# Twelve routed tiles in a turn of the loop, and a batch's last down product behind the next batch's first up product

**Profile.** How to read it: one execution, slowest core, us unless ns; L and a number is a source line. 1 busy time by engine, 2 the same in 40 slices (tenths; PEclk the granted TensorE clock), 3 DMA queues, 4 the chain that set the end, 5 groups by cost and what they waited for, 6 DMA issues and landing times. The chain is left out here.

```text
span 1429.7 us, 18672 instructions
## 1 busy us (share of the span) xinstructions
PE 1241.0 (87%) x6433; PEld 674.6 (47%) x6434; DVE 928.0 (65%) x1237; ACT 637.6 (45%) x1068; POOL 588.9 (41%) x394
## 2 busy tenths in 40 slices
PE   6876887788676769997988699999999999999998
PEld 3444444544453434446766344444344434444443
DVE  6897998999899976875674666544543353342222
ACT  5768876875889862543443333411130113110000
POOL 0876996997899845247781220002000200000000
PEclk8895997898559989999999799999999999999999
DMA  6010112103031015467554452113100220000000
GB/s 240 19 43 32 60 45 89 54 6 119 1 147 38 12 60 182 147 232 214 179 175 136 133 191 80 62 36 92 56 0 1 59 74 0 1 0 30 1 0 30
DMA packets 42976, 110.04 MB, mean 77 GB/s; under 512 B 6260, under 2 KB 7284, under 8 KB 41624
## 3 DMA queue, kind: packets, MB, share of 16 engines
q1 hardware_dynamic: 34920, 82.09, 16.1%
q0 software_dynamic: 7984, 27.01, 6.7%
HBM read 80.89 MB, written 28.18 MB: 76 GB/s over the span
## 5 line engine op out<-in xcount | busy, mean ns | idle before, releaser
L331 POOL TENSOR_TENSOR s_drive<-s_du,s_b_all 128x1024 f32<-128x1024 f32 x128 | 303.8, 2400 | 72.5 <-DVE s_state L683 36.6
L683 DVE TENSOR_TENSOR_SCAN s_state<-scan_decay,s_drive 128x1024 f32<-128x1024 f32 x128 | 290.8, 2277 | 15.4 <-ACT scan_decay L547 6.8
L809 PE MATMUL scan_turned<-kept_ident,s_state 128*128 128x128 f32 x1024 | 185.3, 323 | 85.4 <-ACT s_sz L532 27.5
L809 PEld LDWEIGHTS scan_turned<-kept_ident,s_state 128*128 128x128 f32 x1024 | 138.2, 166 | 168.6 <-DVE s_state L683 91.9
L2182 DVE SCALAR_TENSOR_TENSOR f_hid<-ffn_u,f_sg 128x512 f32<-128x512 f32 x64 | 44.2, 690 | 222.8 <-PE ffn_u L2331 222.8
L2331 PE MATMUL ffn_g<-f_xt,f_wg 128*128 128x512 f16 x768 | 178.0, 382 | 10.3 <-DVE f_hid L2182 9.1
L2039 ACT ACTIVATE f_sg<-ffn_g 128x512 f32<-128x512 f32 x64 | 38.2, 597 | 310.8 <-PE ffn_g L2331 310.8
L2331 PE MATMUL ffn_u<-f_xt,f_wl 128*128 128x512 f16 x768 | 176.2, 379 | 0.0
L2340 PE MATMUL ffn_out<-f_wo,f_h 128*128 128x512 f16 x768 | 175.6, 379 | 0.0
L1969 POOL TENSOR_TENSOR f_rstd<-f_var_eps,f_half 128x4 f32<-128x4 f32 x7 | 7.2, 1028 | 356.5 <-DVE f_var_eps L2114 356.5
L2331 PEld LDWEIGHTS ffn_g<-f_xt,f_wg 128*128 128x128 f16 x768 | 74.8, 98 | 103.5 <-DVE f_hid L2182 11.7
(11 more groups left out here) (304 smaller groups left out, 1779.8 us busy)
## 6 DMA issues: line engine op xcount, KB each, us to landing
expert_out_scratch<-shared_rest SPq DMA_DIRECT2D x39, 256.0 KB
s_b_all<-b_rows_scratch SPq DMA_DIRECT2D x4, 2048.0 KB, 7.6
s_b_all<-b_rows_scratch SPq DMA_DIRECT2D x4, 1536.0 KB, 7.6
shared_raw<-w_down SPq DMA_DIRECT2D x10, 512.0 KB, 5.5
kept_early<-ctx_t SPq DMA_DIRECT2D x8, 512.0 KB, 5.2
shared_rest<-x SPq DMA_DIRECT2D x4, 1024.0 KB, 6.4
xn_scratch<-shared_xn SPq DMA_DIRECT2D x4, 1024.0 KB, 4.9
m_mix<-w_out POOLq DMA_DIRECT2D x8, 512.0 KB, 7.3
```

The source lines that it names most:

```text
L331: nc.gpsimd.tensor_tensor(drive[:, k % RING], du[b % 2][:, 2 * j:2 * j + 2, :], b_all[:, n, :].unsqueeze(1).broadcast_to([P, 2, L]), ALU.m ...
L683: nc.vector.tensor_tensor_scan(dst, by, add, 0.0, ALU.mult, ALU.add).then_inc(scan_done, 1)
L809: mm = nc.tensor.transpose(dst[:, e * P:(e + 1) * P], src(e), ident[:])
```

**Old kernel.**

| what | value |
|---|---|
| median of 3 runs | 1431.96 us (1431.85 to 1437.88) |
| the profiled execution | 1431.51 us, span 1429.7 us |
| TensorE busy | 1241.0 us (87% of the span) |
| VectorE busy | 928.0 us (65%) |
| ScalarE busy | 637.6 us (45%) |
| GpSimd busy | 588.9 us (41%) |
| TensorE busy from 640 to 765 us, in the routed tiles | 113.26 of 125 us |
| TensorE busy from 1147.8 to 1167.9 us, at the change from batch 1 to batch 2 | 16.58 of 20.10 us |

**Reference program.**

```python
# mixture of experts: each token takes its best two of eight, and a shared one
top_logits, top_idx = jax.lax.top_k(xf @ gate_w, 2)
gates = jnp.sum(one_hot(top_idx, E) * softmax(top_logits)[..., None], axis=1)
h = gelu(jnp.einsum('nd,edh->neh', xf, w1) + b1)
routed = jnp.einsum('ne,ned->nd', gates, jnp.einsum('neh,ehd->ned', h, w2) + b2)
shared = gelu(xf @ shared_w1 + shared_b1) @ shared_w2 + shared_b2
x = x + tanh(g_ffn[0]) * (routed + shared)
# attention: layernorm(x) mixed by softmax(query @ key^T) of the context
x = x + tanh(g_xattn[1]) * x_m
# last feed-forward, W1 and W3 2048x512, W2 512x2048
hidden = fwht(silu(layernorm(x) @ W1.T) * (layernorm(x) @ W3.T))
x = x + tanh(g_ffn[1]) * (hidden @ W2.T)
```

**Change tried.** The routed loop makes three turns of twelve tiles; the expert numbers are still loaded for each four tiles. In the last stage the down product of a batch's tile 15 is issued behind the up products of the next batch's tile 0; VectorE's output of the batch (`out_of`) moves behind its work on that tile; and every entry of `LATER_AT` is one tile later. The number of products and their sizes stay.

```diff
--- before.py
+++ after.py
@@ -992,6 +992,7 @@
     ST = SH // P
     SHARED = B * ST
     USES = DT + 1
+    SPAN = 12
     RANK_USE, TABLE_USE, ROWS_USE = USES * B, USES * B + 1, USES * B + 2
     MIXC = D // 8
     with ExitStack() as stack:
@@ -1129,10 +1130,11 @@
             e = experts(engine, 0, 2) if engine else (None, None)
             body(0, 0, 0, (None, e[0]))
             body(1, 1, 0, (None, e[1]))
-            with eng.Fori(0, (RT - 3) // 4) as i:
-                e = experts(engine, i * 4, 6) if engine else (None,) * 6
-                for k in range(2, 6):
-                    body(i * 4 + k, k % 4, i * 2 + k // 2, (e[k - 2], e[k]))
+            with eng.Fori(0, (RT - 3) // SPAN) as i:
+                for first in range(0, SPAN, 4):
+                    e = experts(engine, i * SPAN + first, 6) if engine else (None,) * 6
+                    for k in range(2, 6):
+                        body(i * SPAN + first + k, k % 4, i * (SPAN // 2) + (first + k) // 2, (e[k - 2], e[k]))
             e = experts(engine, RT - 3, 3) if engine else (None,) * 3
             body(RT - 1, (RT - 1) % 4, (RT - 1) // 2, (e[0], e[2]))
             return e[1:]
@@ -1752,7 +1754,7 @@
 
 
     FIRST_AT = dict(experts=2, norm2=3, qk=3, energy=4, exp=6, xq=6, probT=8, product=10, norm3=11, xT=13)
-    LATER_AT = dict(experts=0, norm2=1, qk=1, energy=2, exp=4, xq=5, probT=7, product=9, norm3=10, xT=12)
+    LATER_AT = dict(experts=1, norm2=2, qk=2, energy=3, exp=5, xq=6, probT=8, product=10, norm3=11, xT=13)
     MIX_UP, MIX_DOWN = {0: (2, 3), 1: (4, 5), 2: (8, 9), 3: (12, 13)}, {1: (6, 7), 2: (10, 11), 3: (14, 15)}
     PROBS = 4096.0
     MIX = WS * float(H) ** -0.5
@@ -2225,6 +2227,8 @@
                     if b == 0 and t + 1 < FT:
                         split(t + 1)
                     tile(t, t % 2, b, b == 0 and t < 2)
+                    if b and t == 0:
+                        out_of(b - 1)
                     if b == 0:
                         mix(MIX_UP.get(t, ()))
                         mix(MIX_DOWN.get(t, ()))
@@ -2242,7 +2246,7 @@
                         if t == at["norm3"]:
                             stats_and_norm(2 * b + 3, b + 1, x3_done, LT * (b + 2))
                         turn_lo(b + 1, two(t, at["xT"]))
-                out_of(b)
+            out_of(B - 1)
 
         @block.tensor
         def _(pe):
@@ -2353,17 +2357,20 @@
                 at_tile = LATER_AT if b else FIRST_AT
                 if b:
                     pe.wait_ge(xT_lo, DT * (b + 1))
-                for t in range(FT + 1):
-                    if t < FT:
-                        tile_up(t, b, first=b == 0 and t == 0)
+                for t in range(FT):
+                    tile_up(t, b, first=b == 0 and t == 0)
                     if b == 0:
                         mix(MIX_UP.get(t, ()))
+                    if t == 0 and b:
+                        if b == 1:
+                            pe.wait_ge(mix_lo, FT)
+                        tile_down(FT - 1, (FT - 1) % 2, b - 1, last=True)
                     if t == 1 and b:
                         pe.wait_ge(out_done, LT * b)
                     if t:
                         if b == 0:
                             pe.wait_ge(mix_lo, t)
-                        tile_down(t - 1, (t - 1) % 2, b, first=t == 1, last=t == FT)
+                        tile_down(t - 1, (t - 1) % 2, b, first=t == 1)
                     if b == 0:
                         mix(MIX_DOWN.get(t, ()))
                     if b + 1 < B:
@@ -2374,6 +2381,7 @@
                         turn_prob(b + 1, two(t, at_tile["probT"]))
                         product(b + 1, two(t, at_tile["product"]))
                         turn_x(XT, 2 * b + 3, b + 1, two(t, at_tile["xT"]))
+            tile_down(FT - 1, (FT - 1) % 2, B - 1, last=True)
 
 
 def layout(a):
```

**Effect.** Change in run time: -0.63%.

The change makes the kernel faster by 0.6%: 1426.04 us (median of 9 runs, 1419.52 to 1430.54) beside 1434.62 us for the kernel before on the same chip (median of 9, 1430.63 to 1439.3). The ratio is 0.9937, 95% interval 0.9912 to 0.9962, which is 9.0 us, between 5.5 and 12.6 us. The profiled execution took 1423.64 us.

A forecast was written before the change was run, and what follows sets the result against it. TensorE was taken to bound both places, so only its idle time could be won: 5 us in the routed loop plus 6 us at the batch changes, 11 us in sum, giving 1421 us, between 1413 and 1429 us.

The forecast's parts named there:

- The sum at the changes of batch: Last stage: TensorE's idle time of 3.55 us at two batch changes and 0.87 at the last shrinks, saving 6 us.
- The part given to the moved down product: Last stage, batch changes: the moved down product fills TensorE's first wait; at the last change, with only that wait, 0.87 us.
- the first wait: Last stage, batch change: TensorE waits for tile 0's hidden values with no down product in between; the moved product fills it.
- The term for the loop: Routed loop: nine waits cost 13.1 us; six turns fewer save 8.7 us if the jump costs it all; 5 us counted.
- The premise that TensorE is busy nine tenths of the time: Routed tiles: TensorE bounds them, busy nine tenths of the time, so only its idle time can be won.
- The lower clock: Behind the first batch change: twelve up products took 4.45 us at a lower granted clock; not counted on.
- The way to the other side: Routed loop: the longer body makes engines wait for code inside the turn, losing about 9 us net; about 1435 us.

**Why the prediction was right.**

The change was forecast to save 11 us; it saved 9.0 (5.5 to 12.6), and its main cause is the one forecast for the last stage: a wait of TensorE at the changes from batch 0 to 1 and from 1 to 2, behind the adding of the experts, went because the chain that prepares the next batch begins a tile later. The two waits in the kernel before, and the two that are left after (timelines of TensorE):

```profile
1015.51 4.45 PE L2331 MATMUL ffn_g<-f_xt,f_wg 128*128 128x512 f16 x12 [2.70 <-DVE f_hid L2182]
...
1167.86 2.76 PE L2331 MATMUL ffn_g<-f_xt,f_wg 128*128 128x512 f16 x12 [2.66 <-DVE f_hid L2182]
```

```profile
1021.36 2.76 PE L2335 MATMUL ffn_g<-f_xt,f_wg 128*128 128x512 f16 x12 [1.03 <-DVE f_hid L2184]
...
1169.33 2.76 PE L2335 MATMUL ffn_g<-f_xt,f_wg 128*128 128x512 f16 x12 [1.00 <-DVE f_hid L2184]
```

Shown: with the table of tile numbers alone made a tile later, and nothing else, the kernel took 1427.30 us beside 1433.43, 6.5 us faster, and waits of 2.70 and 2.66 us were gone from its trace.

**The sum at the changes of batch was right as idle time.** It was said that 3.55 us of idle time at each of two changes and 0.87 at the third would shrink to about 1 us, 1 us and nothing, 6 us in all. The trace after has 1.03, 1.00 and 0 us, 5.9 us less. The 1 us had been given without a sum, but the reasoning behind it held: output, store, load and adding take 20 us from the last down product on, before and after, and the work of TensorE beside them is what changed. In the kernel before that was 16.6 us, in the kernel after 19.0. As a time the 6 us were low: with the changes of batch alone, the routed loop left as it was, the kernel took 1425.36 us beside 1433.43, 9.7 us faster (6.5 to 12.9), while that run's trace has 5.1 us less idle time there. The rest is not shown.

**The part given to the moved down product was not its gain.** It was said that the first wait, 0.86 us, is filled by the down product, and it was. But that product moves the output, and with it the store and the load, one pair of up products later against TensorE's own work. Moved alone, with the chain at its old tiles, it made the kernel 9.9 us slower (1444.34 beside 1433.43 us): 8.57 us of waits at a change where there were 3.56. With the chain a tile later it removes three times 0.86 us and brings back two waits of 1.0, a gain of 0.55 us in the traces; with the routed loop as it was, the waits brought back were 0.80 and 2.03 us, a loss of 0.25. The times can't resolve that either: chain and product together 1425.36 us, chain alone 1427.30, with intervals (6.5 to 12.9 and 3.4 to 9.3 us faster) that overlap widely. The prediction did weigh both effects, and its sum came out; it didn't say that the chain alone would do nearly as well.

**The term for the loop was the mis-sized one.** It was said that nine waits at the heads of the turns cost 13.1 us, that six jumps fewer would save 8.7 us if the jump were all of it, and 5 us were counted. The premise that TensorE is busy nine tenths of the time there was a little high: from 640 to 765 us it is busy for 108.27 of 125 us in the trace before, 87%, and not for the 113.26 given with the profile. The trace after has 10.2 us in nine waits, 2.8 us less. With twelve tiles a turn as the only change the nine waits sum to 10.9 us, and the kernel took 1429.88 us beside 1433.43, 3.7 us faster (1.3 to 6.0), so that 5 us is not excluded as a time, while 8.7 is. Shown to be the larger part of the wait at most of the heads: the loads of expert numbers, which stayed. Twelve tiles a turn with one load of 14 numbers at its head left no wait at the start of a tile in the middle of a turn, where there had been 0.55 to 0.72 us at most loads. In the kernel before the heads after the third wait 0.94 to 1.14 us where no gather is late, 1.03 on the mean of five, and with twelve tiles a turn as the only change the loads in the middle of a turn 0.63 on the mean of five, the one long wait left out; so what a turn costs beside its loads is some 0.4 us, an estimate, and six turns fewer are worth some 2.4. The Trainium skill, in "Advanced Engine Details and Errata", section "Control Flow Timing", gives about 51 ns for an unconditional and 108 ns for a compare-and-branch; the 0.4 us estimated here are more than either, and no run times a jump by itself.

**Part of what the loop wins does not reach the next stage.** From the second routed tile's up products to TensorE's last routed products the kernel after takes 137.4 us (642.96 to 780.35) instead of 139.9 (641.76 to 781.61), 2.5 us less; to the first product of the next stage (786.90, before 786.89) it is only 1.2 us less. In each of the seven traces that first product starts 3.17 or 3.18 us after VectorE starts on its last output of the routed tiles. The timeline of VectorE shows that output, in the kernel before and after:

```profile
783.71 0.69 DVE L1559 SCALAR_TENSOR_TENSOR shared_rest<-shared_rest,moe_out 128x512 f32<-128x512 f32 x1 [1.56 <-DMA expert_out_scratch<-shared_rest]
```

```profile
783.73 0.69 DVE L1561 SCALAR_TENSOR_TENSOR shared_rest<-shared_rest,moe_out 128x512 f32<-128x512 f32 x1 [2.84 <-DMA expert_out_scratch<-shared_rest]
```

It waits for a store to free its buffer, 2.84 us instead of 1.56. Over the routed tiles VectorE's waits for these stores go from 4.0 us in two to 10.9 us in five. After:

```profile
DVE shared_rest L1561 <- PE moe_out L1706: 26.5, 23, 2.5
DVE shared_rest L1561 <- DMA expert_out_scratch<-shared_rest: 10.9, 5, 3.1
```

That the stores take back what the faster loop wins is read from these two traces and not shown. With twelve tiles a turn as the only change the waits for stores were 5.6 us and the last one 1.43, and with 14 loads at the head 9.8 and 1.90. Among the traces with the four-tile loop these waits go from 3.4 to 7.4 us, and the way to the next stage from 143.2 to 145.5 us, where the kernel after has 143.9. No run with a third output buffer was made.

**The lower clock was left out of the sum.** Twelve up products that took 4.45 us behind the first change, instead of 2.76, had been noted and not counted. In the kernel after they take 2.76, worth 1.7 us of the 7.9 between the two profiled executions. It isn't the change's doing for certain: with the last stage changed and the four-tile loop kept, a wait of 2.03 us was followed by twelve products in 4.17 us, while with the loop alone changed waits of 2.31 and 2.48 us were followed by 2.76.

**The way to the other side** was a body three times as long that waits for its code inside the turn, with 1435 us. No wait of that kind shows: the body of twelve tiles stayed as long when all its numbers were loaded at its head, and the waits at the starts of tiles in the middle of a turn were gone.

**What to carry to other kernels.**

When a product is moved into a gap, look at what hangs on its end: here the output, a store, a load and the next batch's work did, and the move alone cost 9.9 us, while starting the user of that chain one tile later brought 6.5 us with a single line. The wait at the head of a loop's turn is not the jump's alone; what the head does (here register loads) has to be priced separately, and it stays when the body is only repeated inside the turn. Before unrolling a loop, see what else sits just below the engine that waits: here the stores of two output buffers came next.

**What the runs showed of the hardware.**

- A wait of TensorE of 2.5 to 3.0 us "for nothing the profile shows" stands once between 675 and 706 us in each trace that loads six numbers for each four tiles: at the head of a turn in the loop of four tiles (2.77 us at 677.59 us in the kernel before), and in the middle of one in the loop of twelve (2.49 us at 705.27 us after). So it doesn't hang on the jump. With one load a turn none stands there; the longest, 2.66 us, is then at the first head, where the other traces have 1.75 to 2.06. What makes that one wait longer than the others was not found out.
- The granted clock falls behind some waits and not behind others of the same length. In the kernel before it was 0.62 over the 4.45 us behind a wait of 2.70 us and stayed full behind one of 2.66; with the last stage alone changed it was 0.82 over the 9.5 us behind a wait of 2.03 us, and with one load a turn 0.82 over the 9.5 us behind one of 2.20 us, while the products kept their 2.76 us behind waits of 2.31, 2.44 and 2.48 us. The products stretch to up to 634 ns from 379 in these places. The Trainium skill, in "TensorE: Matmul & The Clock Gate", section "What's actually happening", says the clock has two levels, 1.2 and 2.4 GHz; shares such as 0.62 are then a mixture over the stretch, and the trace agrees, with both 634 and 379 ns among the products of these stretches. One such stretch delayed the products behind it by 1.3 to 1.7 us, of a feed-forward of some 585 us.
